# Attention and routed experts on one core: float32r score parts in two pieces, four heads' scores together, routed rows and sums in portions

## What was changed

The parts become two float32 pieces: the high one keeps the upper bits of a value by an AND on VectorE, the low one is the rest, taken off on GpSimd. Three slots and the shift make 32 rows a head, so four heads fill the 128 rows, and all four heads' scores are issued behind one wait, as float32r matmuls. ScalarE no longer casts parts. The four matmuls at the end of the projection, whose result nobody reads, are gone. In `experts` the rows are loaded in four portions of 2, 6, 7 and 7 tiles and the sums in three of 4, 8 and 10 into the memory that held the parts; the order of SyncE's loads and stores changes; and the loop over tiles is written out.

```diff
-Q_PARTS = (0, 0, 0, 1, 2, 1)
-K_PARTS = (2, 1, 0, 0, 0, 1)
-PARTS = 3
+Q_PARTS = (0, 0, 1)
+K_PARTS = (0, 1, 0)
+PARTS = 2
+HIGH_BITS = -(1 << 12)
-ROW_STEP = 64
+ROW_STEP = FEAT
-STAGE = 4 * 16
+STAGE = 2 * 16
-X_BUFS, Y_BUFS, SUM_BUFS, OUT_BUFS = 4, 8, 4, 4
+Y_BUFS, OUT_BUFS = 8, 4
+X_PORTIONS, SUM_PORTIONS = (0, 2, 8, 15, 22), (0, 4, 12, 22)
...
-                def take_first_part_off(i):
-                    pool.wait_ge(part_ready, part_count(i, 0))
-                    pool.wait_ge(bounded, i + 1)
-                    pool.tensor_tensor(rot[:, i % ROT, :], rot[:, i % ROT, :], m.parts[:, i, 0, :],
-                                       ALU.subtract).then_inc(rest_ready, 1)
+                def take_high_off(i):
+                    pool.wait_ge(high_ready, i + 1)
+                    pool.tensor_tensor(m.parts[:, i, 1, :], rot[:, i % ROT, :], m.parts[:, i, 0, :],
+                                       ALU.subtract).then_inc(low_ready, 1)
...
-                for _ in range(4):
-                    pe.matmul(ps_x[1][:, :], m.w_qkv[:, 0:C], xT[:, 0, :], start=True, stop=True)
-
...
-                    if j < len(ITEMS_P):
-                        act.wait_ge(rotated, j + 1)
-                        act.activation(m.parts[:, j, 0, :], rot[:, j % ROT, :], ACT.Copy).then_inc(part_ready, 1)
-                    if j >= 1:
-                        act.wait_ge(rest_ready, j)
-                        act.activation(m.parts[:, j - 1, 1, :], rot[:, (j - 1) % ROT, :], ACT.Copy)\
-                            .then_inc(part_ready, 1)
...
+                        dve.tensor_scalar(m.parts[:, i, 0, :].bitcast(I32), rot[:, i % ROT, :].bitcast(I32),
+                                          HIGH_BITS, None, ALU.bitwise_and).then_inc(high_ready, 1)
...
-                    if 0 <= j - 2 < len(ITEMS_P):
-                        i = j - 2
-                        dve.wait_ge(part_ready, part_count(i, 1))
-                        dve.tensor_tensor(m.parts[:, i, 2, :], rot[:, i % ROT, :], m.parts[:, i, 1, :],
-                                          ALU.subtract).then_inc(last_part, 1)
...
-def stage_heads(sp, d, m, buf, pairs, head, b, done):
+def stage_heads(sp, d, m, buf, heads, head, b, done):
     for which, dst in enumerate((m.qT[buf], m.kT[buf])):
-        for hh in range(2):
-            src = d.parts[which][bass.ds(head * FEAT, 2 * pairs * FEAT), b * T:(b + 1) * T]
-            src = src.rearrange("(q h f) t -> h f q t", q=pairs, h=2)[hh, :, :, :]
-            sp.dma_start(dst[hh * ROW_STEP:hh * ROW_STEP + FEAT, 0:pairs, :], src).then_inc(done, 16)
+        src = d.parts[which][bass.ds(head * FEAT, heads * FEAT), b * T:(b + 1) * T]
+        sp.dma_start(dst[0:heads * FEAT, :].bitcast(F32), src).then_inc(done, 16)
...
-                    for pair in range(2):
-                        i = 2 * j + pair
-                        pe.wait_ge(exps_done, it * ITEMS + i + 1)
-                        for h in range(2):
-                            rows = slice(h * ROW_STEP, h * ROW_STEP + FEAT)
-                            mm = pe.matmul(ps_s[i % S_BUFS][:, h, q0:QC],
-                                           m.kT[b][rows, pair, kt * P:(kt + 1) * P],
-                                           m.qT[b][rows, pair, c * QC + q0:(c + 1) * QC],
-                                           start=True, stop=True)
-                        mm.then_inc(scores_ready, 1)
+                    pe.wait_ge(exps_done, it * ITEMS + 2 * j + 2)
+                    for h in range(GH):
+                        i = 2 * j + h // 2
+                        rows = slice(h * ROW_STEP, h * ROW_STEP + FEAT)
+                        mm = pe.matmul(ps_s[i % S_BUFS][:, h % 2, q0:QC],
+                                       m.kT[b][rows, kt * P:(kt + 1) * P],
+                                       m.qT[b][rows, c * QC + q0:(c + 1) * QC],
+                                       start=True, stop=True)
+                        if h % 2:
+                            mm.then_inc(scores_ready, 1)
...
                 sp.wait_ge(scattered, 16 * NT)
-                for i in range(X_BUFS):
-                    load(i)
-
+                load(x_in, d.rows, 0, X_PORTIONS[1]).then_inc(loaded[0], 16)
                 with nc.allow_non_contiguous_dma(reason="a number per row"):
                     sp.dma_start(ids[:, :].unsqueeze(2),
                                  d.rows[0:SLOTS, C:C + 1].rearrange("(t p) c -> p t c", p=P))\
                         .then_inc(ids_loaded, 16)
+                for k in range(1, len(X_PORTIONS) - 1):
+                    load(x_in, d.rows, X_PORTIONS[k], X_PORTIONS[k + 1]).then_inc(loaded[k], 16)
                 for n in range(ACT_BASE):
                     store_base(n)
-                for k in range(ACT_BASE, CHUNKS):
-                    load(X_BUFS + k - ACT_BASE)
-                    store_base(k)
-                ahead = X_BUFS + CHUNKS - ACT_BASE
-                load(ahead)
                 sp.wait_ge(sums_scattered, 16 * NT)
-                for i in range(SUM_BUFS):
-                    load_sum(i)
-                for i in range(ahead + 1, ROUTED):
-                    load(i)
-                    if i - 3 >= SUM_BUFS:
-                        load_sum(i - 3)
-                for i in range(ROUTED - 3, ROUTED):
-                    load_sum(i)
+                for k in range(len(SUM_PORTIONS) - 1):
+                    load(sum_in, d.sums, SUM_PORTIONS[k], SUM_PORTIONS[k + 1]).then_inc(sum_loaded[k], 16)
+                for n in range(ACT_BASE, CHUNKS):
+                    store_base(n)
...
-                with pe.Fori(0, (ROUTED - 2) // X_BUFS) as r:
-                    for k in range(X_BUFS):
-                        step(X_BUFS * r + k + 1, r + (k + 2) // X_BUFS, (k + 2) % X_BUFS, (k + 1) % 2)
-                step(ROUTED - 1, 0, 0, 1, last=True)
+                for i in range(1, ROUTED):
+                    step(i, i % 2, last=i == ROUTED - 1)
```

More of the change, by code:

```diff
@@ L18 @@
 F32, BF16 = mybir.dt.float32, mybir.dt.bfloat16
-I32, U32 = mybir.dt.int32, mybir.dt.uint32
+I32, U32, F32R = mybir.dt.int32, mybir.dt.uint32, mybir.dt.float32r
 ACT = mybir.ActivationFunctionType
@@ L145, in project @@
         features_ready, v_ready, v_done = sem("features_ready"), sem("v_ready"), sem("v_done")
-        turned, rotated, rest_ready = sem("turned"), sem("rotated"), sem("rest_ready")
-        part_ready, last_part, bounded = sem("part_ready"), sem("last_part"), sem("bounded")
+        turned, rotated, bounded = sem("turned"), sem("rotated"), sem("bounded")
+        high_ready, low_ready = sem("high_ready"), sem("low_ready")
         greatest, bound_ready = sem("greatest"), sem("bound_ready")
-        def part_count(i, part):
-            return 2 * i + max(1 - i, 0) if part == 0 else min(2 * i + 3, 2 * len(ITEMS_P))
         with nc.Block() as block:
@@ L185, in _ @@
                     for part in range(PARTS):
[L186 to L189, removed]
+                        sp.wait_ge((high_ready, low_ready)[part], i + 1)
                         slots = part_slots(which, part)
@@ L205, in _ @@
                         sp.wait_ge(ctx.parts_stored[0], ctx.PARTS_STORED[0])
-                        stage_heads(sp, d, m, 0, 2, 0, 0, ctx.staged[0])
+                        stage_heads(sp, d, m, 0, GH, 0, 0, ctx.staged[0])
             @block.gpsimd
@@ L231, in add_halves @@
                     if i >= ROT:
-                        pool.wait_ge(last_part, i - ROT + 1)
+                        pool.wait_ge(low_ready, i - ROT + 1)
                     pool.tensor_tensor(rot[:, i % ROT, :], turn[:, i % 2, 0, :], turn[:, i % 2, 1, :],
                                        ALU.add).then_inc(rotated, 1)
-                def take_first_part_off(i):
-                    pool.wait_ge(part_ready, part_count(i, 0))
-                    pool.wait_ge(bounded, i + 1)
-                    pool.tensor_tensor(rot[:, i % ROT, :], rot[:, i % ROT, :], m.parts[:, i, 0, :],
-                                       ALU.subtract).then_inc(rest_ready, 1)
+                def take_high_off(i):
+                    pool.wait_ge(high_ready, i + 1)
+                    pool.tensor_tensor(m.parts[:, i, 1, :], rot[:, i % ROT, :], m.parts[:, i, 0, :],
+                                       ALU.subtract).then_inc(low_ready, 1)
                 pool.affine_select(out=head_of[:, :], in_=m.ones_f[:, 0:H], compare_op=ALU.is_ge, fill=0.0,
@@ L278, in _ @@
                     add_halves(i)
-                    take_first_part_off(i - 1)
-                take_first_part_off(len(ITEMS_P) - 1)
+                    take_high_off(i - 1)
+                take_high_off(len(ITEMS_P) - 1)
             @block.tensor
@@ L373, in _ @@
                 dve.wait_ge(bias_loaded, 4 * 16)
-                for j in range(len(ITEMS_P) + 2):
+                for j in range(len(ITEMS_P) + 1):
                     if j < len(ITEMS_P):
@@ L447, in _ @@
                             sp.nop()
```

(74 more changed lines are left out.)

## The program it belongs to

```python
qkv = x @ W_qkv + b_qkv                       # x: 2 x 1024 x 128
q, k, v = heads(qkv)                          # 16 heads of 8 features
q, k = rope(q), rope(k)
attn = softmax(q @ k^T / sqrt(8) + causal)
x = layernorm(x + (attn @ v) @ W_proj + b_proj)
probs = softmax(x @ Wr)                       # 8 classes
p, e = largest(probs)                         # class 7 has no routed expert
out = 2 * p * swiglu(x, Wu[e], Wg[e], Wd[e])  # zero where e == 7; hidden 512
out = out + swiglu(x, Wu_s, Wg_s, Wd_s)
return layernorm(x + out)
```

## Where the time went without the edit

| | |
|---|---|
| median of 3 runs | 343.77 us (341.96 to 555.14) |
| profiled execution | 342.64 us, span 340.9 us |
| granted TensorE clock, mean | 0.951 |
| TensorE busy | 293.8 us (86%) |
| ScalarE busy | 221.1 us (65%) |
| GpSimd busy | 158.8 us (47%) |
| VectorE busy | 129.0 us (38%) |
| chain that ended last: issue, scatter of results L1010, root L1005 | 6%, 6%, 4% |

### One profiled run, no edit

The page is one execution under the profiler, slowest core; times in us unless marked ns, Lnnn a source line. Parts: engine busy times, 40 slices in busy tenths (PEclk is TensorE's granted clock), DMA queues, the critical chain, the costliest instruction groups (busy, mean ns, idle before and its releaser), DMA issues. The chain is left out here.

```text
span 340.9 us, 6882 instructions
## 1 busy us (share of the span) xinstructions
PE 293.8 (86%) x2184; PEld 159.6 (47%) x2185; DVE 129.0 (38%) x383; ACT 221.1 (65%) x336; POOL 158.8 (47%) x271
## 2 busy tenths in 40 slices
PE   4998769998999898989899789999997487899970
PEld 2354312222222222223134366765597487899960
DVE  0699300202020110202024564475344233678881
ACT  2254369999999999999998575522544234466620
POOL 5698213434242434347522200277787003567773
PEclk9999569999999999999999989999999877999996
DMA  5489968453939798404000000011533301233200
GB/s 153 163 278 292 330 147 284 118 207 97 261 73 191 29 219 47 106 1 108 1 2 3 0 1 2 13 51 54 95 87 93 79 0 43 61 87 90 59 21 1
DMA packets 43324, 33.65 MB, mean 99 GB/s; under 512 B 12085, under 2 KB 35512, under 8 KB 43299
## 3 DMA queue, kind: packets, MB, share of 16 engines
q1 hardware_dynamic: 41570, 30.28, 36.9%
q0 software_dynamic: 1728, 3.05, 2.7%
HBM read 18.98 MB, written 14.85 MB: 99 GB/s over the span
## 5 line engine op out<-in xcount | busy, mean ns | idle before, releaser
L736 ACT ACTIVATE p_sb<-ps_s 128x1024 f32<-128x1024 f32 (+1 forms) x192 | 139.2, 834 | 14.5 <-PE ps_s L674 12.7
L774 POOL TENSOR_SCALAR_AFFINE_SELECT p_sb<-p_sb 128x256 f32<-128x256 f32 x128 | 50.9, 407 | 89.1 <-ACT p_sb L736 87.8
L648 PE MATMUL ps_pv<-p_sb,v_st 128*32 128x512 f32 (+3 forms) x768 | 83.0, 504 | 5.7 <-DVE o_sb L792 5.7
L674 PE MATMUL ps_s<-qT,kT 56*128 56x512 bf16 (+3 forms) x384 | 53.8, 337 | 7.8 <-ACT p_sb L736 5.8
L674 PEld LDWEIGHTS ps_s<-qT,kT 56*128 56x128 bf16 x384 | 15.1, 93 | 70.2 <-ACT p_sb L736 59.4
L792 DVE COPY o_sb<-ps_pv 128x512 f32<-128x512 f32 x16 | 11.1, 692 | 69.2 <-PE ps_pv L648 68.5
L978 POOL DMA_INDIRECT expert_in<-rows,ex_slot_to x16 | 15.5, 972 | 31.2 <-DVE ex_slot_to L1383 26.6
L648 PEld LDWEIGHTS ps_pv<-p_sb,v_st 128*32 128x32 f32 x768 | 15.4, 109 | 29.5 <-issue 16.0
L1234 ACT ACTIVATE ex_tileT<-ps_xe 128x128 f32<-128x128 f32 x22 | 6.1, 276 | 33.8 <-PE ps_xe L1131 33.8
L1005 POOL TENSOR_TENSOR ex_tile_rstd<-ex_tile_var,half 128x1 f32<-128x1 f32 x22 | 12.4, 566 | 31.3 <-DVE ex_tile_var L1439 31.3
L1248 ACT ACTIVATE ex_w_now<-w_ug 128x1024 f32 x22 | 23.2, 1056 | 5.3 <-issue 5.3
(11 more groups left out here) (151 smaller groups left out, 387.9 us busy)
## 6 DMA issues: line engine op xcount, KB each, us to landing
qT<-q_parts SPq DMA_DIRECT2D x16, 224.0 KB
kT<-k_parts SPq DMA_DIRECT2D x16, 224.0 KB
w_ug<-in_L_ffn_Wu SPq DMA_DIRECT2D x1, 1792.0 KB, 10.2
w_ug<-in_L_ffn_Wg SPq DMA_DIRECT2D x1, 1792.0 KB, 10.4
q_parts<-parts SPq DMA_DIRECT2D x4, 384.0 KB, 3.6
k_parts<-parts SPq DMA_DIRECT2D x4, 384.0 KB, 4.0
ex_x_in<-expert_in SPq DMA_DIRECT2D x22, 64.5 KB, 2.2
ex_sum_in<-sums SPq DMA_DIRECT2D x22, 64.5 KB, 1.8
```

The lines of the kernel that those rows point to most:

```text
L648: mm = pe.matmul(ps_pv[h * VW:(h + 1) * VW, q0:QC], m.v_st[b][:, kt, h, :], p_sb[:, j % P_SLOTS, h, q0:QC], start=j in CHUNK_START, stop=j ...
L674: mm = pe.matmul(ps_s[i % S_BUFS][:, h, q0:QC], m.kT[b][rows, pair, kt * P:(kt + 1) * P], m.qT[b][rows, pair, c * QC + q0:(c + 1) * QC], s ...
L736: act.activation(p_sb[:, j % P_SLOTS, 2 * pair:2 * pair + 2, q0:QC], ps_s[i % S_BUFS][:, :, q0:QC], ACT.Exp, scale=SCALE)\
L774: pool.affine_select(out=block_, in_=block_, compare_op=ALU.is_ge, fill=0.0, base=0, pattern=[[0, 2], [1, P]], channel_multiplier=-1)\
```

## A guess before measuring

Attention was taken as bound by ScalarE, the last stage by TensorE at 2.79 us a tile plus waits for routed rows. 343.8 - 15 (last stage) - 3 (start) + 2 (attention) = 328 us, 8 in 10 between 321 and 336.

## Measured

New time over old: 0.9643, so faster.

The kernel after takes 329.1 us (median of 4 runs, 327.45 to 331.6) against 342.87 us before, a ratio of 0.9643 with a 95% interval of 0.9592 to 0.9693: about 12 us shorter. The ratio is of fast runs alone: one of the four executions before took 555.14 us, and 342.87 is the median of all four. The profiled execution took 327.45 us, its span is 325.7 us, against 342.64 and 340.9.

What follows compares the result with a forecast made beforehand.

Steps and rivals of the forecast that it cites:

- the main term: Last stage: requesting all routed rows before the late stores and sums saves 15 us.
- The start: Start of attention: without idle matmuls, with a third fewer stores and a shorter chain per item, about 3 us earlier.
- attention: Attention: four heads take what two took, 0.39 us; issuing together uncovers 0.2 us behind short diagonal groups, 2 us longer.
- the routed tiles' term: Last stage, second to last tile's gate product: 72.8 us against 20 x 2.79 = 55.8; 15 us gain counted.
- the same subtraction: Last stage: 72.8 us less 55.8 leaves 17 us; two kept for sums or the ids' load, 15 counted.
- Half clock behind the gaps: Last stage: tiles behind waits for rows run at half clock, eight matmuls in 1.91 us in place of 1.06.
- The way to slower: Attention's scores: new format takes several passes or four row groups do not overlap, 376 us; slower by over 2%: 0.05.

## Looking back

### Why the prediction was right

I forecast 328 us with a range of 321 to 336; 329.1 us were measured. The total was right; the main term held, and two smaller ones were each too small, with opposite signs. The start came 3.0 us better than forecast, attention 5.8 us worse, and the other stages together 2.0 us better. That these misses leave 0.8 us of the 16 forecast was luck; the routed tiles' term, 15 us forecast and 15.6 measured, was not.

**The main cause is the order of row loads and stores in the last stage: its tile steps lost 15.6 us, and the whole profiled span 15.2.** The routed tiles' stage was bound by TensorE at 2.79 us a tile, but its rows came late: SyncE held the row loads of tiles 5 and 6 behind stores of rows that VectorE finishes late, and that of tile 8 behind a load of sums that waited for one of four buffers. The waits fed one another: VectorE made the rows of the fourth store at 266.80 to 267.91 us, behind its work on the tile that TensorE could start only at 263.65. From the second to the last tile's gate product (a tile's first product with its expert's weights) the kernel before took 73.0 us, the kernel after 57.4 us; 20 steps of 2.79 us are 55.8. With this stage's change alone the kernel took 325.91 us (ratio 0.9551), with 57.3 us there. With everything changed but two stores put back ahead of row loads it took 341.05 us (ratio 0.9993), with TensorE waiting 1.80 and 8.05 us for rows again; the second wait is 3.4 us longer than before because tile 6 came in one load with 15 others. What the third wait, behind the sums, was worth by itself was not tried. I had forecast 15 us, by the same subtraction (my 72.8 us was the chain's figure) with 2 us kept back for late sums or the load of the row numbers. Neither came late, but 1.6 us went all the same: five steps took 2.90 to 3.33 us, and the only idle time in them that the profile puts down to another engine is 0.27 us for VectorE's copy of a tile's result. The Trainium skill says of a transfer, in "DMA: Bandwidth & Descriptors", section "Anatomy of one DMA — SWDGE (gpsimd) path", that the DMA engines don't wait on semaphores; the issuing sequencer does, before it dispatches. By that rule one wait delays all that the sequencer has still to issue. The trace agrees: before, the row load for tile 6 was issued at 268.35 us, right behind a store issued at 267.93, and tile 6's transpose began at 271.22.

**Half clock behind the gaps.** The subtraction included it: behind the 4.68 us gap the eight matmuls of a product took 1.91 us, and up to 1.92 behind the 3.12 us gap, against 1.06. Not every gap did this, as I had written: behind the one of 1.74 us the products took 1.10 and 1.06. After, the granted clock is 1.00 from 254 to 311 us.

**The start, forecast 3 us earlier, was 6.0 earlier.** Two limits were there, and the forecast gave them too little. Without the four idle matmuls alone, the first scores moved from 44.18 to 41.97 us; with the new parts as well, to 38.18; with the new parts but the idle matmuls kept, they stood at 44.57. So with the idle matmuls in, the new parts brought nothing; without them they brought the rest. What the forecast undersized is how much earlier SyncE issues its last store of parts: 35.70 us against 40.72. Without idle matmuls the first scores follow that store by 2.5 to 2.7 us in every run (39.45 and 41.97, 35.70 and 38.18); with them they follow the last idle matmul by 1.9 to 2.1 us. The start itself varies: in two more kernels with the projection of the kernel after, the first scores started at 39.29 and 39.84 us, so against this one profile of before the gain is 4.3 to 6.0 us, 2.2 of it from the matmuls and 2.1 to 3.8 from the parts; the kernels with the projection of before started at 43.68 to 44.36. The idle matmuls did not keep the clock up for long either. In the kernel before they ran at half clock themselves (8 records in 6.61 us). The granted clock was full from 42 to 45 us, when TensorE did next to nothing, and 0.50 from 45 to 51 us; in the kernel after it was 0.50 from 38 to 50.

**Attention, forecast 2 us longer, was 7.8 longer.** This step failed in size. I took four float32r heads to need the 0.39 us of two bf16 ones, and let the joint wait (one wait for all four heads' scores in place of one for each pair) cost 0.2 us behind each short diagonal group, 2 us in all. A turn (four heads, 24 groups of scores) has eight groups of 128 or 256 columns, so my own 0.2 us made 6.4 us over four turns: the count was wrong. The joint wait alone measured 1.2 us a turn, which spread over those eight groups is 0.15 us each. Measured: 0.50 us for four heads at 512 columns, and a turn of 37.73 in place of 35.95 us, over four turns some 7 us. From the first scores to the first copy of outputs it was 18.16 in place of 16.31 us; with the idle matmuls put back it was 17.54, so at most 0.6 of these 1.9 us come from their absence. The causes were told apart by crossing them. The joint wait on bf16 products gave 37.12 us a turn and made the kernel before slower (345.15 us, ratio 1.0123); float32r products with a wait for each pair gave 37.27; both gave 37.73. Either alone costs 1.2 to 1.3 us a turn, and together they are partly hidden by one another. ScalarE was idle for 0.63 us in 20 before and is for 1.34 after; from 50 to 190 us the profile puts 9.2 us of its idle time down to waits for scores, in 27 waits, against 5.3 us in 12 before. TensorE did not have more to do (its scores took 44.7 us in all in place of 53.8); a pair's scores were ready later. Each float32r product takes 0.49 us at the median, against 0.38, and its weights 181 ns against 92. The Trainium skill, in "TensorE: Matmul & The Clock Gate", section "Weight-path perf modes", says the fast weight load is on for 128 weights whose type is not FP32. The loads' factor of two agrees with that rule if float32r counts as FP32 there; that a plain float32 load of 128 columns takes 192 ns in the same trace fits it, but no run here shows it. The product's 0.11 us does not come from four row groups in place of two: where two float32r products of 512 columns ran by themselves, in the kernel with a wait for each pair, they took 0.50 us as well. The format and the rows of a product (32 in place of 56) changed together and were not told apart.

**The balance.** -6.0 + 7.8 - 1.2 - 15.6 - 0.2 = -15.2 us in the profiled pair; the ratio of the timed runs gives about -12. My sum also started from 343.8 us, where 13 later runs of the kernel before had a median of 342.11. Everything outside the routed tiles' steps comes to +0.4 us by this sum, and with the last stage changed alone the span was 323.3 us against 325.7 for the whole change: taken together the rest of the change brought nothing, and may have cost 2.4 us (3.2 by the medians, 325.91 and 329.1). The 1.2 us ahead of the tiles come mainly from the first transposes and projection behind attention, 1.94 and 1.89 us at half clock before and 1.06 and 1.16 after.

**The way to slower** that was named, several passes or no overlap of the row groups, did not come: four heads of 512 columns took 0.50 us, not 1.7.

### What to carry to other kernels

Look in the issuing engine's own timeline for loads whose data is ready but that stand behind a store still waiting: moving such loads ahead of the wait is worth the gap, plus the steps at half clock behind it. In a stage where one engine is 97% busy, look not only at how long its feeder works but at when each first result is ready: here the feeder's work shrank and the stage grew. Count the short items in all turns before pricing a wait on them. Where two limits end at nearly the same time, test each with the other present and absent: here taking one away moved the start by 2.2 us, taking the other away by nothing, and both by 4.3 to 6.0.

### What the runs showed that was not expected

- A start that is 2.2 us earlier moved nothing that the timed runs could show (ratio 1.0014, 0.9984 to 1.0045, with the idle matmuls out of the kernel before). In the profiled pair the span is 1.6 us shorter, and the later stage took 74.6 us for its tile steps in place of 73.0. Most of that, 1.3 us, is the step behind its first wait for rows: the wait was 2.09 us in place of 1.74, and the product behind it took 1.92 us, at half clock, in place of 1.06. This is read from one profile of each kernel.
- Two changes that cost a turn 1.2 and 1.3 us alone cost 1.8 together, so undoing only one of them (a wait for each pair, 329.46 us) gave back nothing that could be measured.
- One load of 16 tiles (1032 KB) took 6.2 us to land, so the tile at its head waited 8.05 us where it had waited 4.68 with a load of its own: when a load is late, a large portion makes it later.
- The last stage alone was the fastest kernel run (325.91 us, against 329.1 for the whole change): what the earlier start gave, the longer attention took. An earlier start with attention as it was before was not run together with the new last stage.
